# Layer one of a relational graph network: ScalarE column tiles in place of its row gathers, turned cells in one PSUM bank, and type weights of each layer's last pair in two halves

## What was changed

In layer one the 8 "act_rows" tiles become 24 "act" column tiles: 128 column copies each, spread over 8 slots, so two groups of 8 copies in every slot from 0 to 191; their use is at slots 15, 23, 31 and so on to 199. SP's tiles there go from 14 to 13, now 16 slots apart and the last at slot 188 in place of 198. POOL is left with 795 gathers in place of 810, and with 100 in place of 102 of the first 26 slots. `ps_w` is taken by the look-up in layer one, so the transposed columns go to `ps_r[1]`, all turned cells go through `ps_r[0]` alone, and PE looks up the slot before's cells ahead of turning the next ones. In all three layers, `apply_types_of_last` multiplies slot 206's half of the last pair (64 columns) before slot 207's sums, into `ps_o[1]`, and slot 207's half after them, into `ps_o[0]`; DVE adds each half as it comes.

```diff
-SYNC_TILES = (14, 13)
-SPACE = 24
-COLUMNS = {"act": (GT - 2, (0, 6)), "dve": (GT - 3, (0, 11))}
+SYNC_TILES = (13, 13)
+COLUMNS = {"act": (GT - 2, (8, 6)), "dve": (GT - 3, (0, 11))}
...
-    at = spread(16, NQ - 14, SYNC_TILES[1]) if kind else [14, 24] + spread(G + 2, NQ - 10, SYNC_TILES[0] - 2)
+    at = spread(16, NQ - 14, SYNC_TILES[1]) if kind else [14, 24] + spread(G + 2, NQ - 20, SYNC_TILES[0] - 2)
     owned = {q * GT + GT - 1: "sync" for q in at}
-    if kind == 0:
-        owned.update({q * GT + GT - 2: "act_rows" for q in range(G, NQ - 8, SPACE)})
...
+        def out_bank(q):
+
+            return (q // 2 + (q == NQ - 1)) % 2
+
+        def turned_cols(who, n, kind):
+
+            bank = {"act": ps_w, "dve": ps_r}[who][n % 2] if kind else ps_r[1]
+            return bank[:, 0:P]
...
-                    if q % 2 == 0:
-
-                        take(dve, o_full[(q - 2) // 2 % 2])
-                        dve.sem_inc(sums_free[(q - 2) // 2 % 2], 1)
+                    if q % 2 == 0 or q - 2 == NQ - 1:
+
+                        take(dve, o_full[out_bank(q - 2)])
+                        if q - 2 != NQ - 2:
+                            dve.sem_inc(sums_free[(q - 2) // 2 % 2], 1)
...
-                            turned(q - 1 + AHEAD, ps_r[(q - 1 + AHEAD) % 2])
-                        for n, tile in enumerate(tiles):
-                            for k in range(P // LOADS):
-                                if tile // GT - G + 1 + k * 3 // 2 == q:
-                                    gather_rows(x, n, tile, k * LOADS)
-                                    if k + 1 == P // LOADS and n + 2 < len(tiles):
-                                        row_numbers(tiles[n + 2], n % 2)
+                            turned(q - 1 + AHEAD, ps_r[0])
...
+            def apply_types_of_last(q):
+
+                b, half = q // 2 % 2, slice(q % 2 * GT * WIN, (q % 2 + 1) * GT * WIN)
+                if q % 2 == 0:
+                    take(pe, a_free)
+                    pe.sem_inc(a_free, 1)
+                else:
+                    take(pe, sums_full[b])
+                bank = out_bank(q)
+                take(pe, o_free[bank])
+                for r in range(R):
+                    ins = nc.tensor.matmul(ps_o[bank][:, half], w_rel[:, r, :],
+                                           sums[:, b, r, :, :].rearrange("p t w -> p (t w)")[:, half],
+                                           start=(r == 0), stop=(r == R - 1))
+                ins.then_inc(o_full[bank], 1)
...
+                        if q == NQ - 2:
+                            apply_types_of_last(q)
                         if q + 1 < NQ:
                             sum_edges(q + 1, kind)
-                        if q % 2 == 1:
+                        if q == NQ - 1:
+                            apply_types_of_last(q)
+                        elif q % 2 == 1:
                             apply_types(q // 2)
...
-                        if look and 1 <= q and q - 1 + AHEAD < NQ:
-                            turn(q - 1 + AHEAD, ps_r[(q - 1 + AHEAD) % 2])
                         if look and 2 <= q and q - 2 + AHEAD < NQ:
                             look_up(q - 2 + AHEAD)
+                        if look and 1 <= q and q - 1 + AHEAD < NQ:
+                            turn(q - 1 + AHEAD, ps_r[0])
```

More of the change, by code:

```diff
@@ L268, in rgcn @@
         act_idx_in = pair("act_idx_in")
-        act_rows_in = pair("act_rows_in")
         act_cols_ready = sem("act_cols_ready")
@@ L694, in add_out @@
             def add_out(start, q, t):
-                b, at = q // 2 % 2, (q % 2 * GT + t) * WIN
+                b, at = out_bank(q), (q % 2 * GT + t) * WIN
                 here = out_t[:, bass.ds(start[t], WIN)]
@@ L717, in land_columns @@
                 take(dve, dve_cols_turned)
-                nc.vector.tensor_copy(ring[:, tile // GT % G, tile % GT, :], turned_cols("dve", n))\
+                nc.vector.tensor_copy(ring[:, tile // GT % G, tile % GT, :], turned_cols("dve", n, 1))\
                   .then_inc(dve_cols_in, 1)
@@ L758, in slot @@
                     take(dve, weights_step)
-                if q >= 2 and q % 2 == 1:
+                if q >= 2 and (q % 2 == 1 or q - 2 == NQ - 2):
                     dve.wait_ge(added, 1)
-                    dve.sem_inc(o_free[(q - 2) // 2 % 2], 1)
+                    dve.sem_inc(o_free[out_bank(q - 2)], 1)
                 for n, (tile, at) in enumerate(column_tiles("dve", 0 if look else 1)):
@@ L923, in _ @@
             idx_of = [act.alloc_register(f"act_idx_done{b}") for b in range(2)]
-            rows_of = [act.alloc_register(f"act_rows_done{b}") for b in range(2)]
-            for reg in idx_of + rows_of:
+            for reg in idx_of:
                 act.reg_mov(reg, 0)
@@ L931, in row_numbers @@
                    .then_inc(act_idx_in[b], 16)
[L933 to L948, removed]
             def dve_row_numbers(tile, b):
@@ L966, in copy_columns, with land_columns @@
                     ins.then_inc(act_cols_ready, 1)
-            def land_columns(n, tile):
+            def land_columns(n, tile, kind):
                 take(act, act_cols_turned)
-                nc.scalar.copy(ring[:, tile // GT % G, tile % GT, :], turned_cols("act", n)).then_inc(act_cols_in, 1)
+                nc.scalar.copy(ring[:, tile // GT % G, tile % GT, :], turned_cols("act", n, kind)).then_inc(act_cols_in, 1)
             def turned(q, bank):
@@ L998, in layer_sums @@
                 look = kind == 0
-                tiles = [i for i in range(NT) if OWNERS[kind].get(i) == "act_rows"]
                 mine = column_tiles("act", kind)
@@ L1003, in layer_sums @@
                     act.sem_inc(root_added, 1)
-                    for b, tile in enumerate((tiles + [tile for tile, _ in mine])[0:2]):
+                    for b, tile in enumerate([tile for tile, _ in mine[0:2]]):
                         row_numbers(tile, b)
@@ L1029, in layer_sums @@
                             if at[-1] + LAND == q:
-                                land_columns(n, tile)
+                                land_columns(n, tile, kind)
                         for n, (tile, at) in enumerate(dves):
@@ L1033, in layer_sums @@
                                 dve_row_numbers(dves[n + 2][0], n % 2)
[L1035 to L1038, removed]
                     act.sem_inc(sync_pass_open, 1)
@@ L1229, in _ @@
             rows_of = {who: [pe.alloc_register(f"{who}_needed{b}") for b in range(2)]
-                       for who in ("sync", "act_rows")}
+                       for who in ("sync",)}
             for regs in rows_of.values():
@@ L1233, in _ @@
                     pe.reg_mov(reg, 0)
-            rows_in = {"sync": sync_rows_in, "act_rows": act_rows_in}
+            rows_in = {"sync": sync_rows_in}
             cols_ready = {"act": act_cols_ready, "dve": dve_cols_ready}
```

8 lines of the change are left out of this document (3 added, 5 removed).

## The computation

```python
for r in range(R):                                   # 8 edge types
    mask = (edge_type == r).astype(x.dtype)
    agg = segment_sum(x_src * mask[:, None], dst, num_segments=n)
    cnt = segment_sum(mask, dst, num_segments=n)
    out = out + (agg / jnp.maximum(cnt, 1.0)[:, None]) @ W[r]
# before the loop: out = x @ W_root + b; relu after layers 1 and 2
...
x = _layernorm(x + gnn(x), axis=-1)
```

## The kernel as it stood

| what | value |
|---|---|
| median of 3 runs | 3106.48 us (3105.36 to 3108.71) |
| profiled execution, its own time | 3107.02 us |
| its span, first to last instruction | 3105.2 us |
| PE, POOL, DVE, ACT busy | 67%, 72%, 58%, 47% of the span |
| mean granted PE clock | 0.802 |
| layer one's slots on PE | from 184.68 to 1080.94 us of the span |
| layers two and three | about 980 us each |

### Its profile

How to read it: one execution, slowest core, us unless ns; L and a number is a source line. 1 busy time by engine, 2 the same in 40 slices (tenths; PEclk the granted TensorE clock), 3 DMA queues, 4 the chain that set the end, 5 groups by cost and what they waited for, 6 DMA issues and landing times. The chain is left out here.

```text
span 3105.2 us, 100185 instructions
## 1 busy us (share of the span) xinstructions
PE 2077.3 (67%) x13106; PEld 1917.0 (62%) x13106; DVE 1813.1 (58%) x10398; ACT 1463.8 (47%) x9497; POOL 2234.3 (72%) x2361
## 2 busy tenths in 40 slices
PE   7977777777767666665566666666666666566566
PEld 6856666666666545665565666665565556556566
DVE  5545544445444346666666666664666666666665
ACT  1132222222222156666666666645666666666664
POOL 6647777777777657777777777747777777777772
PEclk9988888889888777777877767787777777777778
DMA  3112222222222132222222222222222222222232
GB/s 105 50 33 56 56 56 56 56 56 56 56 56 56 47 90 56 56 56 56 56 56 56 56 55 56 56 77 62 56 56 56 56 56 55 56 56 56 56 96 64
DMA packets 117512, 182.61 MB, mean 59 GB/s; under 512 B 45039, under 2 KB 76242, under 8 KB 116850
## 3 DMA queue, kind: packets, MB, share of 16 engines
q0 software_dynamic: 75072, 153.90, 19.1%
q1 hardware_dynamic: 39510, 21.71, 2.5%
q10 hardware_dynamic: 2268, 0.59, 0.1%
HBM read 166.42 MB, written 9.60 MB: 57 GB/s over the span
## 5 line engine op out<-in xcount | busy, mean ns | idle before, releaser
L478 POOL DMA_INDIRECT ring<-node_table,src_t x1536 | 1455.5, 948 | 524.5 <-issue 372.6
L1265 PE MATMUL ps_a<-onehot,ring 128*128 128x128 f32 x4992 | 874.1, 330 | 888.8 <-PEq L302 793.1
L1265 PEld LDWEIGHTS ps_a<-onehot,ring 128*128 128x128 f32 x4992 | 760.6, 233 | 953.5 <-issue 858.0
L688 DVE TENSOR_SCALAR onehot<-iota,key,weight 128x128 f32<-128x128 f32 x2496 | 886.7, 369 | 351.5 <-DVEq L302 344.1
L964 ACT COPY act_cols<-h_t 128x1 f32 x8448 | 897.4, 187 | 396.6 <-issue 375.4
L478 POOL DMA_INDIRECT ring<-in_x,src_t x810 | 776.3, 958 | 297.7 <-issue 187.7
L1275 PE MATMUL ps_o<-sums,w_rel 128*128 128x128 f32 x4992 | 925.9, 364 | 61.0 <-PEq L302 60.8
L1275 PEld LDWEIGHTS ps_o<-sums,w_rel 128*128 128x128 f32 x4992 | 904.3, 280 | 69.8 <-issue 69.4
L993 ACT COPY sums<-ps_a 128x512 f32<-128x512 f32 x624 | 365.7, 586 | 912.5 <-ACTq L302 865.3
L712 DVE COPY dve_cols<-h_t 128x1 f32 x4608 | 552.4, 154 | 414.6 <-issue 246.1
L699 DVE TENSOR_TENSOR out_t<-out_t,ps_o 128x16 f32 x2496 | 439.1, 176 | 46.2 <-DVEq L302 28.0
(11 more groups left out here) (148 smaller groups left out, 587.9 us busy)
## 6 DMA issues: line engine op xcount, KB each, us to landing
ring<-node_table SPq DMA_DIRECT2D x3328, 0.5 KB
ring<-in_x SPq DMA_DIRECT2D x1792, 0.5 KB
ring<-node_table,src_t POOLq DMA_INDIRECT x1536
ring<-in_x ACTq DMA_DIRECT2D x1024, 0.5 KB
ring<-in_x,src_t POOLq DMA_INDIRECT x810
node_table<-ring SPq DMA_DIRECT2D x24, 256.0 KB
out_rows<-ring SPq DMA_DIRECT2D x12, 256.0 KB
w_rel<-in_L_gnn_Ws SPq DMA_DIRECT2D x3, 512.0 KB
```

The lines of the kernel that those rows point to most:

```text
L478: nc.gpsimd.indirect_dma_start(out=ring[:, q % G, t, :], out_offset=None, in_=source, in_offset=bass.IndirectOffsetOnAxis(ap=src_t[:, q * ...
L688: ins = nc.vector.tensor_scalar(onehot[:, b, t, :], iota_1[:, :], key[:, col:col + 1], weight[:, col:col + 1], ALU.is_equal, ALU.mult)
L1265: ins = nc.tensor.matmul(ps_a[b][:, t * KEYS:(t + 1) * KEYS], ring[:, q % G, t, :], onehot[:, b, t, :], start=True, stop=True)
```

## On the chip

New time over old: 0.9943, so faster.

The changed kernel takes **3090.26 us**, the median of 4 runs (3088.31 to 3091.16). The kernel before took 3107.6 us beside it (4 runs, 3105.36 to 3110.13). The ratio is 0.9943, with a 95% interval of 0.9926 to 0.9960: faster by 0.57%, or 17.3 us. The forecast was 3085.1, with a range of 3081 to 3098.

The account below looks back on a forecast made before the run. POOL's gathers were taken to set layer one's end. Gathers 18.9, layer one's last pair 2.0 and the other layers' last pairs 1.0 made 21.9 us off 3107.02, so 3085.1 us, range 3081 to 3098.

Parts of the forecast that it names:

- what bounds layer one: Layer one: POOL's gathers set its end; 13 fewer after the pause put the last gather at 1057.3, 18.9 us earlier.
- rival A: Last pairs, all layers: a half costs as much as a whole, weights being loaded anew; 3090 us, chance 0.12.
- the step: POOL's time from gather to gather in layer one: 1.2529 us in place of 1.2565, as ACT's row DMAs go.
- the moving columns set the step, so I take a half: Last pair's type multiplications: a half group of 64 moving columns costs about half of a whole group's 1.95 or 3.65 us.
- layers two and three: Last pair there: DVE is late, not PE, so halves gain 0.5 us in each layer, 1.0 for both.
- Layer one's last pair: End of layer one: a half of 2.0 us and four adds in place of eight gain 2.0 us.
- The pace of the loop: PE in layer one: 4.0 to 4.2 us a slot, under the 4.25 allowed, so copies cost nothing on the path.
- ACT's holds over three slots: Layer one, cast to evacuation: 3 x 2.85 = 8.6 us with copies, against 2 x 4.18 = 8.4 with row DMAs.
- all eight waits: PE's 26.1 us of waits for row DMAs in layer one: 18 us or so go with the act_rows tiles.
- SP's tiles: Layer one: SP's tiles of 67.5 us each hold PE's mean pace to about 4.03 up to slot 188; 32 us of cover.
- Rival B: Layer one: ACT's copies make the loop the bound, from 4.25 us a slot upwards; 3111 or 3171 us, chance 0.15.

Follow-up runs that it names:

- columns_only: The changed kernel with the last pair's type weights in one piece again in all layers; 3095.22 us, ratio 0.9962.
- halves_only: The kernel before with the last pair in two halves in every layer, keeping its tiles; 3107.09 us, ratio 1.0005.
- no_act_tiles: The changed kernel without ACT's 24 column tiles in layer one, so POOL fetches them; 3118.65 us (one run).
- halves_64_weight_columns: The changed kernel with each half multiplying by only the first 64 of the 128 columns of each type's weights; 3095.27 us (one run).
- halves_32_columns: The changed kernel with each half multiplying only the first 32 of its 64 columns; 3093.98 us (one run).
- halves_in_layer_one: The changed kernel with halves in layer one alone, the last pair whole in layers two and three; 3088.25 us, ratio 0.9944.

## Afterwards

### Why the prediction was right, and where it failed

**Right: what bounds layer one.** POOL, without a pause, with the last gather at 1057.85 (forecast 1057.3). In their traces columns_only has the earlier last gather and halves_only does not; no_act_tiles shows it from the other side, with 22 gathers more and 28.4 us. The median, 3090.26, falls on rival A's 3090.0 and not on my 3085.1, and that is chance: A added 18.9 for gathers and took off 1.3 and 0.6 for the last pairs, and none of the three came so.

**A term with a wrong reason: the step.** I took 1.2529 us in place of 1.2565 because ACT's row DMAs go, and counted 18.9 where the count of gathers alone gives 16.3. The profile after has 1.2538, near to it. But halves_only keeps these DMAs and has (1074.38 - 188.26) / 707 = 1.2533, where columns_only, on the same chip with copies, has 1.2537; and no_act_tiles, with nothing in their place, has 1.2560, as has halves_64_weight_columns, on the same chip with copies. The step varies between executions from 1.252 to 1.2565, whatever ACT does. So 16.3 us are the change's, and the 2.0 beyond are how the two profiles fell. With 16.3 for the gathers, 3.1 for layer one's end and -0.8 for the other two layers the sum is 18.6, against 17.3 in the medians and 21.9 in the forecast.

**The step that failed: "the moving columns set the step, so I take a half".** The earlier trace rows are passes at the slower step, with one weight column and 128 moving ones; the group that I set beside them had 128 of both. Equal steps show that 128 moving columns alone are enough for such a step, not that the load of 128 weight columns is shorter. At the low clock halves_32_columns has the same 0.213 us with 32 moving columns, and at the high clock 0.112 for 32 as for 128; halves_64_weight_columns, with half the weight columns, has 0.058. So a half costs a whole at either clock, as rival A had it. The rule that I set against my step, of the Trainium skill's page "TensorE: Matmul & The Clock Gate", section "LDWEIGHTS (loading the stationary operand)", gives 107 ns for 128 columns. At a granted clock of 1.00 the traces agree, with 112 ns from pass to pass and 58 for half the columns; at 0.50 they don't, with 213, and no run halved the weight columns there.

In layers two and three a half at the price of a whole gives what rival A said, a small loss: 0.4 each (A: 0.3). halves_in_layer_one takes it back. The half between the two slots' sums holds slot 207's back from 2.78 us behind slot 206's to 4.51; four adds less at the end return most of it.

**Layer one's last pair: right for the adds, wrong for the types.** It gained 3.1, not 2.0, though a half costs a whole, and rival A's loss of 1.3 did not come. Four adds in place of eight gave 1.9, about as forecast: from the types' end to the next stage are 2.55 us, where there were 4.44. The types gave 1.7, less 0.5 for a later start. Both the forecast and A priced the halves at the low clock, and that is not the clock they ran at; so the short second half, which the forecast had from fewer columns, is luck. The first half fills the time in which PE would wait for the last gather, and the granted clock is high for it and for the second half; columns_only, with that wait open, has 0.50. Over the ten traces of kernels with halves in this place the second half has a granted clock of 0.86 to 1.00, and with 128 weight columns it lasts 1.94 to 2.20 us; the two traces without have 0.53 and 0.50, with 3.65 and 3.75 us for the whole. That the filled wait is what keeps the clock up is a reading of these, not shown: other work put into that wait was not tried, and at the end of layer two of halves_32_columns the clock fell in the second half, to 0.60 over it, with no wait for a gather ahead of it.

**The pace of the loop: right side, wrong size.** I expected 4.0 to 4.2 us a slot and it is 3.617. I added ACT's holds over three slots, 8.6 us against 8.4, as if only the sum counted. I also took all eight waits of the earlier trace rows for ACT's, where six were. With no hold at all, in no_act_tiles, the pace is 3.43. My reading is that a hold costs only what doesn't fit into its own slot, so that two of 4.18 in three slots cost more than three of 2.85 to 3.14; holds of other lengths were not tried by themselves.

**SP's tiles** hold PE up as foreseen, six times and up to 10.2 us, and this stayed covered: POOL sets the end.

**Rival B** did not come, but its mechanism is real and begins just beyond the change. The forecast put its threshold at 4.25 us a slot; with 7 slots to a tile the loop stands at 4.26 and the further 3.8 us of gathers are swallowed; with 6 it is at 4.63, where layer two's copies, as many to a slot, gave 4.67. The third group costs much more than its own 1.30 us: from 3.62 to 4.34 over slots 2 to 74, with 0.29 groups more in the mean. About half of that is PE itself, which the granted clock of 0.85 makes slower; I had left the clock out of the loop's pace. What comes first, the longer waits or the lower clock, these runs do not tell.

**Everything else, +1.9 us,** was not forecast. It lies in stages that the change does not touch: 2.0 of it in layer three from layer two's end to slot 206's sums, 978.3 us before and 980.3 after. With the same program this stretch takes 978.3 to 982.9 us over the twelve traces, so I leave it as scatter.

### What to carry to other kernels

When work moves from the engine that sets a stage's end to another, ask how long that engine is held at a stretch within one turn of the loop, and not only for the sum; find the turn's length at which the bound changes, because the gain ends there at once; and look at the granted clock in the loop, because a loop with more waits in it can also have slower passes. Splitting a matrix multiplication by its moving columns saved no time on TensorE here, as the weights are loaded for each piece; it paid where the first piece filled a wait on the path and less work was left behind the second. A step of 1.25 us times 700 shows differences of 2 us between executions of one program, so take a saved count at one step, not the count and the step.

### What of the hardware was not expected

- Multiplications of this type with 128 weight columns take 1.95, 1.90 and 1.87 us for 16 passes with 128, 64 and 32 moving columns at a granted clock of 1.00, 0.112 us from pass to pass; with 64 weight columns and 64 moving ones 1.15 and 0.058. At 0.50 the step with 128 weight columns is 0.213, for 32 moving columns (halves_32_columns) as for 128 (columns_only).
- The same types took 3.75 us as one group at a granted clock of 0.50, after waits of 1.56 and 1.15 us on either side of slot 207's sums, and 1.90 and 1.97 as two half groups at 1.00 and 0.97 where PE had worked through the first of these waits.
- The same passes of layer one's slots 2 to 74 kept PE busy for 216.39 us at a granted clock of 0.96 and for 243.79 at 0.85, with 2 and with 2.29 groups of copies a slot on ACT.
- POOL's gathers follow each other at 1.252 to 1.2565 us over a layer, with ACT issuing row DMAs (1.2565, 1.2533), copying columns (1.2538) or doing neither (1.2560).
